# A graph network on one core: the order in which the adjacency's tiles are built

### Which function is being tuned?

```python
dst = (3125 * uniform(100000) ** 2).astype(int32)          # sorted; src is drawn evenly
cnt = zeros((3125, 4)).at[dst, edge_type].add(1.0)
inv_deg = 1.0 / maximum(cnt[dst, edge_type], 1.0)
X = layernorm(x)
for l in range(4):
    h = einsum('ni,rio->rno', X, W[l])
    agg = segment_sum(h[edge_type, src] * inv_deg[:, None], dst, 3125)
    out = agg + X @ root[l] + bias[l]
    X = X + elu(layernorm(out) * gamma[l] + beta[l])
x = x + X
x = x + top2_of_8_experts(layernorm(x))
```

### Which lines change?

Build and dense work of layer 0 take the tiles as BUILT lists them: 10 and 9, then 0 to 8. The slots of edges, the saved tiles and their loads are numbered by place in that list, while the rows of X, the inverse degrees and the stores of features go by node tile (`nodes_of`, `built_as`). The comparisons that find each slot's first edge cover a wider range where a block of 128 slots spans both ends of the nodes, and their scratch becomes float16 and longer. Five estimated costs in `steps` change: the transpose of a finished tile, its products, the gather's issue and landing, the chunk and the dense step.

```diff
--- before.py
+++ after.py
@@ -25,6 +25,7 @@
 GPT = TN // GD
 W = TN * R
 NEAR = 11
+BUILT = 10, 9, 0, 1, 2, 3, 4, 5, 6, 7, 8
 GS = 12
 OW_ = 3
 S = 12
@@ -122,7 +123,8 @@
         self.routes = math.ceil(T / RT)
         TD = self.TD = NEAR
         self.G = TD * GPT
-        self.groups = [capacity(expected(GD * g, GD * g + GD)) for g in range(self.G)]
+        self.begin = [TN * t + GD * g for t in BUILT for g in range(GPT)]
+        self.groups = [capacity(expected(n, n + GD)) for n in self.begin]
         self.slots = [(g, j) for g, n in enumerate(self.groups) for j in range(n)]
         self.P = len(self.slots)
         self.PT = math.ceil(self.P / 128)
@@ -133,7 +135,7 @@
         self.of_tile = [(TD + j, i) for j, n in enumerate(self.CH) for i in range(n)]
         self.first = [sum(self.groups[:g]) for g in range(self.G + 1)]
         self.nodes = [between(TN * t, TN, 128 * i - HEAD, 128 * i + 128) for t, i in self.of_tile]
-        self.part = [between(GD * g, GD, 128 * j - HEAD, 128 * j + 128) if j else (0, GD) for g, j in self.slots]
+        self.part = [between(self.begin[g], GD, 128 * j - HEAD, 128 * j + 128) if j else (0, GD) for g, j in self.slots]
         self.width = [R * (b - a) for a, b in self.nodes]
         self.ow_at = [sum(self.width[q // 5 * 5:q]) for q in range(self.NCH)]
         self.OWW = max(a + w for a, w in zip(self.ow_at, self.width))
@@ -145,14 +147,14 @@
 
 
 
-        near = [(GD * g, GD * g + GD, j, j + 1 == self.groups[g]) for g, j in self.slots]
+        near = [(self.begin[g], self.begin[g] + GD, j, j + 1 == self.groups[g]) for g, j in self.slots]
         far = [(TN * t, TN * t + TN, i, i + 1 == self.CH[t - self.TD]) for t, i in self.of_tile]
         self.table = [[[0.0] * self.NK for _ in range(128)] for _ in range(NV)]
         self.heads = []
         for k in range(self.NK):
             mine = near[128 * k:128 * k + 128] if k < self.PT else far[128 * (k - self.PT):][:128]
-            low = max(0, int((expected(0, mine[0][0]) - 1000) / HEAD))
-            self.heads.append((low, min(NH, int((expected(0, mine[-1][0]) + 1000) / HEAD) + 2)))
+            low = max(0, int((expected(0, min(x[0] for x in mine)) - 1000) / HEAD))
+            self.heads.append((low, min(NH, int((expected(0, max(x[0] for x in mine)) + 1000) / HEAD) + 2)))
             for p in range(128):
                 a, b, j, last = mine[p] if p < len(mine) else mine[-1][:2] + (0, False)
                 values = [a, 256 * j, 100 * a, j == 0 and p < len(mine), 100 * (b - a) if last else -1e9, low - 1]
@@ -186,6 +188,10 @@
         if n < 5 * TD + 5:
             return (0, 2, 3, 4, 1)[n - 5 * TD]
         return (5, 0, 2, 3, 4, 1)[(n - 5 * TD - 5) % 6]
+
+    def nodes_of(self, t):
+
+        return BUILT[t] if t < self.TD else t
 
     def tile_of(self, l, i):
         return i if l != 1 else (i - 1) % self.TD
@@ -420,7 +426,7 @@
                 later(time["pe"] + 0.2, "inverse", 0, n)
             elif what == "turn":
                 order.append(("xt", l, n))
-                time["pe"] += 0.5
+                time["pe"] += 0.35
                 p = self.pair_of[n]
                 turned[n] = run("act", 0.4) + 0.1
                 pairs.append(p)
@@ -440,7 +446,7 @@
                 run("dve", 4.0)
             else:
                 order.append(("w", l, n))
-                time["pe"] += 3.7
+                time["pe"] += 3.4
                 later(time["pe"] + 0.3, "post", l, n)
                 if n + 1 == 3 * T_:
                     order.append(("xo", L - 1, 0))
@@ -468,8 +474,8 @@
                 else:
                     time["pe"] += 0.1
                 due(time["pe"])
-            self.done.append((l, t, kind))
-            self.place[l, t] = f
+            self.done.append((l, self.nodes_of(t), kind))
+            self.place[l, self.nodes_of(t)] = f
             self.pair_of[f] = p
             order.append(("fin", l, f))
             at = run("dve", 1.5, max(time["pe"] + 0.4, loaded[t] if l == 0 else 0.0))
@@ -519,7 +525,7 @@
             def gather(q):
                 if q < self.NCH:
                     order.append(("gather", l, q))
-                    rows[q] = run("pool", 1.27) + 6.0
+                    rows[q] = run("pool", 1.3) + 7.5
 
             def window(b):
                 if 5 * b < self.NCH:
@@ -541,7 +547,7 @@
                             far_pair = take(l, "far", t)
                             time["pe"] += 0.4
                         order.append(("chunk", l, q))
-                        time["pe"] += 0.23
+                        time["pe"] += 0.21
                         if q % 5 == 4:
                             window(q // 5 + 3)
                         gather(q + GS)
@@ -593,7 +599,7 @@
                         if dense_pair is None:
                             dense_pair = take(l, "dense", t)
                         order.append(("dense", l, dense))
-                        time["pe"] += 0.93
+                        time["pe"] += 0.9
                         n = l * 5 * TD + dense // 5
                         if kk % 5 == 4:
                             while loads and user.get(self.slot_of(loads[0]), 1e9) <= n:
@@ -649,6 +655,11 @@
 
         p, f = self.pair_after[l, kind, t]
         return p, 0 if f is None else f + 1
+
+    def built_as(self, f):
+
+        t = self.done[f][1]
+        return BUILT.index(t) if t < self.TD else t
 
     def dense_groups(self, f):
 
@@ -748,8 +759,8 @@
         self.EVS = raf[0:TN, 4000:5600].rearrange("p (e w) -> p e w", w=2)
         self.PAD = raf[0:128, 5600:5664].rearrange("p (e w) -> p e w", w=2)
         self.HB = raf[:, 5664:5664 + NH]
-        self.CMP = raf[:, 8800:9300]
-        self.GAB = raf[:, 9300:9300 + 2 * L * D].rearrange("p (w l d) -> p w l d", w=2, l=L)
+        self.CMP = raf[:, 8800:10400].bitcast(F16)
+        self.GAB = raf[:, 10400:10400 + 2 * L * D].rearrange("p (w l d) -> p w l d", w=2, l=L)
         self.GP = xpf[:, 0:c.NK * 260].rearrange("p (k e w) -> p k e w", k=c.NK, w=2)
         self.FQ = xpf[:, 2600:2600 + 4 * c.NG * 128].rearrange("p (v g e) -> p v g e", v=4, g=c.NG)
         self.b1s = free[0:32, 0:256].bitcast(F32)
@@ -1089,23 +1100,23 @@
 def inverse_in(e, c, m, s, l, n):
 
     if l == 0:
-        t, k = n, int(n >= c.TD)
+        t, k, tile = n, int(n >= c.TD), c.nodes_of(n)
         e.wait_ge(s["ind"], 32 * c.inv_count[t])
         before = t - c.TD * k
         if before:
-            e.wait_ge(s["sev"], c.place[0, t - 1] + 1)
+            e.wait_ge(s["sev"], c.place[0, c.nodes_of(t - 1)] + 1)
     else:
-        t, k = c.done[n][1], n % 3
+        tile, k = c.done[n][1], n % 3
         e.wait_ge(s["sev"], max(T, n - 2))
         if n < T + 3:
             e.wait_ge(s["deg_mm"], T)
             e.wait_ge(s["ind"], 32 * T)
-    e.dma_start(m.INVB[:, k, :], m.IND[t].partition_broadcast(128)).then_inc(s[f"inv{k}"], 16)
+    e.dma_start(m.INVB[:, k, :], m.IND[tile].partition_broadcast(128)).then_inc(s[f"inv{k}"], 16)
 
 
 def inverse_there(e, c, s, l, f):
 
-    t = c.done[f][1]
+    t = c.built_as(f)
     if l == 0:
         k = int(t >= c.TD)
         e.wait_ge(s[f"inv{k}"], 16 * (t - c.TD * k + 1))
@@ -1134,7 +1145,7 @@
             if c.inv_count[i] > 1:
                 e.wait_ge(s["ind"], 32 * (c.inv_count[i] - 1))
             for p, n in ROWS:
-                e.dma_start(m.IND[i].rearrange("(n r) -> n r", r=R)[p:n], m.INVA[p:n, i, :]).then_inc(s["ind"], 16)
+                e.dma_start(m.IND[c.nodes_of(i)].rearrange("(n r) -> n r", r=R)[p:n], m.INVA[p:n, i, :]).then_inc(s["ind"], 16)
         elif what == "inv":
             inverse_in(e, c, m, s, l, i)
         elif what == "load":
```

### What did one profiled run look like?

The page is one execution under the profiler, slowest core; times in us unless marked ns, Lnnn a source line. Parts: engine busy times, 40 slices in busy tenths (PEclk is TensorE's granted clock), DMA queues, the critical chain, the costliest instruction groups (busy, mean ns, idle before and its releaser), DMA issues. The chain is left out here.

```text
span 2456.6 us, 48620 instructions
## 1 busy us (share of the span) xinstructions
PE 2043.8 (83%) x16548; PEld 1307.5 (53%) x16548; DVE 1591.8 (65%) x5358; ACT 799.9 (33%) x1632; POOL 1369.7 (56%) x1393
## 2 busy tenths in 40 slices
PE   0576999999998888898998888898888988739991
PEld 0333656555654555565554555554555555538880
DVE  5985789877864576676546666754576777643334
ACT  1664566655651111111112111210111211237770
POOL 2134546555522777777077777745777777522230
PEclk9687999999999999999999999998999999759995
DMA  5699545444554887666488677765766665322225
GB/s 152 164 281 276 158 131 155 140 146 138 146 171 140 266 240 226 221 217 200 134 250 261 231 233 243 219 189 173 260 219 202 205 189 178 101 63 71 75 73 171
DMA packets 215195, 448.63 MB, mean 183 GB/s; under 512 B 42478, under 2 KB 138722, under 8 KB 213287
## 3 DMA queue, kind: packets, MB, share of 16 engines
q1 hardware_dynamic: 136023, 261.82, 34.7%
q0 software_dynamic: 67168, 172.52, 23.1%
q10 hardware_dynamic: 11760, 11.08, 1.6%
HBM read 344.26 MB, written 100.70 MB: 181 GB/s over the span
## 5 line engine op out<-in xcount | busy, mean ns | idle before, releaser
L1400 POOL DMA_INDIRECT n_BIG<-n_xd,n_SIDX x1200 | 1228.1, 1023 | 789.6 <-PE n_PS L1894 276.4
L1873 PE MATMUL n_PS<-n_BIG 125*128 125x500 f16 x4400 | 1084.6, 382 | 16.9 <-DVE n_BIG L1541 13.9
L1873 PEld LDWEIGHTS n_PS<-n_BIG 125*128 125x128 f16 x4400 | 395.6, 99 | 367.0 <-issue 41.6
L1894 PE MATMUL n_PS<-n_OW,n_BIG 128*128 128x116 f16 (+24 forms) x4800 | 353.6, 207 | 129.9 <-DMA n_BIG<-n_xd,n_SIDX 129.0
L1894 PEld LDWEIGHTS n_PS<-n_OW,n_BIG 128*128 128x128 f16 x4800 | 291.9, 99 | 307.8 <-DMA n_BIG<-n_xd,n_SIDX 175.4
L1587 DVE TENSOR_TENSOR n_ST<-n_PS,n_INVB 128x500 f32<-128x500 f32 x200 | 200.2, 1042 | 136.1 <-PE n_PS L1873 38.9
L1914 PE MATMUL n_PS<-n_BIG,n_tabs 128*128 128x256 f16 x2400 | 287.9, 278 | 0.0
L1496 DVE TENSOR_SCALAR n_OW<-n_io,n_tabs 128x116 f16<-128x116 f16 (+24 forms) x1200 | 214.7, 277 | 98.5 <-PE n_PS L1894 98.4
L1914 PEld LDWEIGHTS n_PS<-n_BIG,n_tabs 128*128 128x128 f16 x2400 | 240.1, 100 | 32.7
L1291 ACT ACTIVATE n_tabs<-n_ST 128x1000 f16<-128x1000 f32 x100 | 103.8, 1038 | 342.0 <-DVE n_ST L1587 305.2
L1613 DVE SCALAR_TENSOR_TENSOR n_U<-n_PS,n_cw,n_BI 125x256 f32<-125x256 f32 x100 | 48.2, 482 | 252.6 <-PE n_PS L1914 252.3
(11 more groups left out here) (274 smaller groups left out, 2211.6 us busy)
## 6 DMA issues: line engine op xcount, KB each, us to landing
n_BIG<-n_a SPq DMA_DIRECT2D x160, 625.0 KB, 4.3
n_a<-n_BIG SPq DMA_DIRECT2D x11, 3125.0 KB, 12.0
n_xg<-n_tabs SPq DMA_DIRECT2D x53, 481.9 KB
n_INVB<-n_ind SPq DMA_DIRECT2D x100, 250.0 KB
n_BIG<-n_xd,n_SIDX POOLq DMA_INDIRECT x1200
n_BIG<-in_L_ffn_W_dram SPq DMA_DIRECT2D x32, 512.0 KB, 5.0
n_xd<-n_BIG SPq DMA_DIRECT2D x75, 112.0 KB
n_whl<-n_BIG SPq DMA_DIRECT2D x16, 512.0 KB, 7.7
```

The lines of the kernel that those rows point to most:

```text
L1400: e.indirect_dma_start(m.GR[:, g % GS, :], None, m.XD[l % 2][:, :], bass.IndirectOffsetOnAxis(ap=m.SIDX[:, i:i + 1], axis=0)).then_inc(s[f ...
L1873: ins = e.matmul(m.bank(2 * p + h, 0, W), m.xps[l % 2][0:TN, part, D * k + 128 * h:D * k + 128 * h + 128], m.RA[0:TN, c.slot_of(n), W * (k ...
L1894: ins = e.matmul(m.bank(2 * p + h, at, c.width[q]), m.GR[:, g % GS, D * part + 128 * h:D * part + 128 * h + 128], ow, start=False, stop=Fa ...
```

### How fast was the old version?

| | before |
|---|---|
| median of 3 | 2461.95 us (2461.39 to 2463.11) |
| profiled execution | 2458.58 us, span 2456.6 us |
| TensorE busy | 2043.8 us (83%) |
| VectorE busy | 1591.8 us (65%) |
| GpSimd busy | 1369.7 us (56%) |
| ScalarE busy | 799.9 us (33%) |

### Faster or slower?

The kernel needs nearly the same time, 0.48% less.

The changed kernel takes 2453.8 us (median of 20, 2443.42 to 2463.95), the kernel before 2465.35 us in as many runs (2451.7 to 2479.78). The ratio is 0.9952 with a 95% interval of 0.9936 to 0.9969: faster by about 12 us. The execution profiled after took 2463.95 us (span 2462.2), the slowest of its 20, and that of before 2458.58 us, under its median.

The account below looks back on a forecast made before the run. Nothing was taken to bound the first 300 us for long, with TensorE waiting in turn for one-hot operands and a transfer; layer 0 is TensorE-bound after that. Sum: 2462 - 12 + 2 - 12 = 2440 us, range 2412 to 2470 us.

Parts of the forecast that it names:

- Dense steps of a light tile fill TensorE's idle time while the heavy tile is built: Layer 0, 100 to 160 us: dense work starts after about 50 one-hot slots and fills some 20 us of TensorE idle time.
- The wider comparisons that find first edges take 2 us: Early part of the kernel: the wider head comparisons take 2 us of the early gain of about 12 us.
- The zero rows are issued no later than before: Layer 0: about 25 MB, roughly 100 us; the first tile's wait for inverse degrees amid them grows 5 to 10 us.
- the order's term: First 300 us: early gain of about 12 us from dense work in TensorE's idle time, after the longer first wait.
- The strongest way to the other side: Inverse degrees queue behind all zero rows, VectorE stands some 40 us, gathers fit worse: 2480 us; slower had chance 0.19.
- The new costs save 12 of the 130 us that TensorE waits for gathered rows: All layers: the new estimate reorders dense steps and chunks, taking 12 us off TensorE's 129.9 us idle ahead of chunks.
- The later landing time is what puts dense steps in front: All layers: a later landing time for gathers puts a few more dense steps ahead of chunks, the reason for 12 us.

### Why the time fell by half a per cent: two large effects of opposite sign

The change made the kernel faster by about 12 us (ratio 0.9952). That is the sum of two effects, each far larger than forecast, and one of them of the wrong sign. With the new building order alone the kernel took 2509.84 us, ratio 1.0178, some 44 us slower. With the new estimated costs alone it took 2424.02 us, ratio 0.9825, some 43 us faster. The two multiply to 1.0000, and together they measured 0.9952. Whether they also help each other by these 12 us isn't shown: the intervals leave it open, and both kernels had a small edit of loads that the changed kernel hasn't.

The main cause of the loss is a queue. SyncE sends all plain transfers in the order of one list, and the list gives it a write of zero rows for the expert buffer (481.9 KB) with each of the first 54 blocks. The two light tiles have 50 of those blocks in only 100 slots of edges, so these writes came in a rush, 12 of them ahead of the weights, 25 ahead of the edge counts of the first tile and 37 ahead of the maximum of the weights. SyncE sat 22.59 us on the first twelve. TensorE then waited 30.2 us for the counts and 27.7 us behind VectorE, which stood 28.7 us at the maximum; these 57.9 us stand against 53.3 us by which layer 0 grew, from 682.1 to 735.4 us. With the same rows written from block 75 on, the changed kernel took 2389.07 us, ratio 0.9679, and its layer 0 took 666.9 us: the zero rows cost 67 us in the new order, against 22 us in the old one, both with the new costs.

The main cause of the gain is the estimated costs, TensorE's above all: alone they brought 31 of the 43 us. By which step of the list they do so was not found.

Point by point:

- *Dense steps of a light tile fill TensorE's idle time while the heavy tile is built: 20 us, 12 of them left after a longer first wait.* The step holds only in a kernel without the queue: with the zero rows late in both, the new order took 2389.07 and the old one 2403.8 us, 14 us apart by their ratios, and in the new one TensorE worked 188.4 us of the first 300, before the change 172.8. In the kernel as changed this step failed: TensorE worked 133.6 us there, and the order cost 44 us.
- *The wider comparisons that find first edges take 2 us.* So they do: the ten of them took 7.9 us on VectorE, before 5.9 us.
- *The zero rows are issued no later than before, so the first finish waits, 5 to 10 us longer, for its inverse degrees behind them.* This is the step that failed and turned the sign of the order's term. It priced one of the transfers behind those rows, and put the others at nothing. The wait for inverse degrees fell, from 16.4 to 7.8 us, but three other reads in the same queue, the counts that the inverse degrees are made from, the weights and their maximum, held engines for 30.2, 17.2 and 28.7 us, in part at the same time. The list asks for the weights when half of the first tile's slots are built: that is slot 25 now, behind 12 blocks and so 12 zero rows, and was slot 100, behind 7.
- *The strongest way to the other side: VectorE stands some 40 us in program order behind all the zero rows, 2480 us.* A stand of that size came about, 17.2 and 28.7 us, 46 us in all, but at the weights and their maximum; the inverse degrees held VectorE for 7.8 us. This way was ranked too low, and the time didn't end there because the costs gave back as much: with the new order alone it went past it, to 2509.84 us. Its other half, that the new order fits the gathers worse, shows in a wait but not in time: with the order alone TensorE's idle time ahead of chunks, the products that sum gathered rows, rose from 129.9 to 152.0 us, yet the layers behind layer 0 took 1696.0 us, before 1697.9.
- *The new costs save 12 of the 130 us that TensorE waits for gathered rows.* The direction was right and the term was mis-sized: 43 us. In the kernel with the costs alone, layers 1 and 2 are 23.9 and 15.4 us shorter, and waits for rows fall there by 19.3 and 16.4 us. Over the whole kernel the idle time ahead of chunks falls by 24.4 us, from 129.9 to 105.5, so these waits don't account for all of the 43 us.
- *The later landing time is what puts dense steps in front.* That was the wrong part of the reason. With the gather's two costs alone the kernel took 2456.65 us, ratio 0.9967; with TensorE's four alone, 2434.5 us, ratio 0.9876. A TensorE that the list takes to be faster brought more than rows that it takes to be later. That this packs more dense steps between two gathers is argued, not shown: the idle time ahead of chunks fell by 15.3 and 13.7 us in these two kernels, nearly the same, where the times differ by 22 us.

The forecast of 2440 us thus lay near the measured 2453.8 us by luck: two errors, 54 us too good on the order and 31 us too bad on the costs, cancelled in large part.

### What carries over to other kernels?

When work is moved earlier, look up what else is tied to its place in the list: here bulk writes that nothing in layer 0 waits for rode on the block count and came ahead of three reads that held TensorE and VectorE. Cost each transfer behind them in the same queue, not only the one that waited in the old trace. And measure a retuned estimate apart from the change that it comes with, since this static order gained 43 us from costs that differ by 2 to 30%.

### What did the runs show of the hardware that was not expected?

Issuing took much longer while earlier transfers were still moving: the two loads of the weights held SyncE for 0.96 us with no zero row ahead of them and for 4.87 us behind twelve. Of the seven zero rows behind a wait of SyncE, at 186 us, the first two took 0.42 and 0.49 us to issue and the other five 1.54 to 1.96 us; one, at 150.6 us, behind the store of the built tile (3,125 KB), took 14.89 us. So an engine that only issues became as slow here as the transfers, and what stood behind them in its program wasn't even asked for. In the two slices without matmuls the granted clock of TensorE was 0.51 and 0.50, the lower of its two levels (1.2 GHz), and in the slices behind them 0.72 and 0.67 on average; with the zero rows late the same two slices had matmuls in them, and a clock of 0.86 and 1.00.
